# LSTM bias in the input weights, end states kept in SBUF, input product one group later

## The edit

The bias row (length 1024, b_ih + b_hh, scaled) is no longer added by a matmul of ones against bf16 pieces. In the setup TensorE sums the columns of the scaled input weights, VectorE takes that sum from the bias and adds 1/256 of the rest to each row of the weights, and the turned x gets +1 on its way out of PSUM. The end states are copied inside SBUF by VectorE in place of two DMA stores and two loads. TensorE no longer stands still at the transition for the copies of the shifted states; VectorE and ScalarE make these later, inside turn 33. `x_product` comes after group 7 in place of group 6.

```diff
@@ vector, setup
-                follow(v.tensor_copy(pieces, gates[:, :]), 3)
-                v.tensor_scalar(xp[:, :], pieces, ident[:, 0:1], None, ALU.mult)
-                follow(v.tensor_tensor(gates[:, :], gates[:, :], pieces, ALU.subtract), 4)
-                follow(v.tensor_copy(pieces, gates[:, :]), 5)
-                v.scalar_tensor_tensor(out=xp[:, :], in0=pieces, scalar=ident[:, 1:2], in1=xp[:, :], op0=ALU.mult, op1=ALU.add)
-                follow(v.tensor_tensor(gates[:, :], gates[:, :], pieces, ALU.subtract), 6)
-                follow(v.tensor_copy(pieces, gates[:, :]), 7)
-                v.scalar_tensor_tensor(out=bias[:, :], in0=pieces, scalar=ident[:, 2:3], in1=xp[:, :], op0=ALU.mult, op1=ALU.add)
+                dve.wait_ge(row_sum_mm, 1)
+                follow(v.tensor_tensor(gates[:, :], gates[:, :], ps_gg[:, :], ALU.subtract), 3)
+                for k in range(KD):
+                    v.scalar_tensor_tensor(out=wih[:, k, :], in0=gates[:, :], scalar=1.0 / D, in1=wih[:, k, :],
+                                           op0=ALU.mult, op1=ALU.add).then_inc(bias_step, 1)
@@ tensor, setup
+                pe.wait_ge(wih_scaled, 2)
+                for h in range(2):
+                    for k in range(KD):
+                        last = nc.tensor.matmul(ps_g[h], ones, wih[:, k, h * HALF:(h + 1) * HALF], start=k == 0, stop=k == KD - 1)
+                last.then_inc(row_sum_mm, 1)
@@ scalar, x_turned
-                    nc.scalar.copy(xnT[:, :, :].rearrange("p k q -> p (k q)"), ps_x[:, 0:D]).then_inc(xnT_ready, 1)
+                    nc.scalar.activation(xnT[:, :, :].rearrange("p k q -> p (k q)"), ps_x[:, 0:D], ACT.Identity,
+                                         bias=ONE, scale=1.0).then_inc(xnT_ready, 1)
@@ scalar, turn
+                    if isinstance(n, int) and n == WARM + 1:
+                        act.wait_ge(shift_mm, 1)
+                        nc.scalar.copy(hT[:, :, :].rearrange("p k q -> p (k q)"), ps_h[:, 0:D]).then_inc(shifted_h, 1)
@@ scalar, transition
-                    act.wait_ge(h_ready, WARM)
-                    act.dma_start(end_dram[0], h2[:, :]).then_inc(end_stored, 16)
-                    act.dma_start(end_dram[1], c2[:, :]).then_inc(end_stored, 16)
-                    act.wait_ge(shift_mm, 1)
-                    nc.scalar.copy(hT[:, :, :].rearrange("p k q -> p (k q)"), ps_h[:, 0:D]).then_inc(shifted_h, 1)
+                    pass
@@ vector, turn, ahead of new_cell
+                    if isinstance(n, int) and n == WARM + 1:
+                        dve.wait_ge(shift_mm, 1)
+                        v.tensor_copy(c2[:, :], ps_x[:, D:2 * D]).then_inc(shifted, 1)
+                        dve.wait_ge(shifted, 1)
@@ vector, transition
-                    dve.wait_ge(end_stored, 32)
-                    dve.wait_ge(shift_mm, 1)
-                    v.tensor_copy(c2[:, :], ps_x[:, D:2 * D]).then_inc(shifted, 1)
+                    dve.wait_ge(h_ready, WARM)
+                    v.tensor_copy(ends[:, 0, :], h2[:, :])
+                    v.tensor_copy(ends[:, 1, :], c2[:, :])
@@ tensor, x_product
-                    nc.tensor.matmul(ps_g[h], ones_b[:, :], bias[:, h * HALF:(h + 1) * HALF], start=True, stop=False)
                     for k in range(KD):
-                        last = nc.tensor.matmul(ps_g[h], xnT[:, k, :], wih[:, k, h * HALF:(h + 1) * HALF], start=False, stop=k == KD - 1)
+                        last = nc.tensor.matmul(ps_g[h], xnT[:, k, :], wih[:, k, h * HALF:(h + 1) * HALF], start=k == 0, stop=k == KD - 1)
@@ tensor, turn
-                        if prev and j == 6:
+                        if prev and j == 7:
                             x_product(m, 0)
                             x_product(m, 1)
                         if prev and j == 9:
+                            if isinstance(n, int) and n == WARM + 1:
+                                pe.wait_ge(shifted_h, 1)
                             h_product(m)
@@ tensor, transition
-                    pe.wait_ge(shifted, 1)
-                    pe.wait_ge(shifted_h, 1)
@@ sync, last stage
-                sp.dma_start(x_in[:, 0, :], end_dram[0]).then_inc(end_in, 16)
-                sp.dma_start(x_in[:, 1, :], end_dram[1]).then_inc(end_in, 16)
-                sp.wait_ge(end_in, 32)
```

More of the change, by code:

```diff
@@ L66, in adj_ffn_kernel @@
     x1_dram = nc.dram_tensor("x1_dram", [P, L, D], F32, kind="Internal").ap()
-    end_dram = nc.dram_tensor("end_dram", [2, P, D], F32, kind="Internal").ap()
     base_dram = nc.dram_tensor("base_dram", [P, L, D], F32, kind="Internal").ap()
@@ L91, in adj_ffn_kernel @@
         whh = sb("whh", [P, KD, G4])
-        bias = sb("bias", [P, G4], BF16)
+        ends = sb("ends", [P, 2, D])
         xp = sb("xp", [P, G4])
@@ L118, in adj_ffn_kernel @@
         spread = sb("spread", [P, SETS, SETS])
-        ones_b = sb("ones_b", [P, P], BF16)
         flag = sb("flag", [P, 2], I32)
@@ L141, in adj_ffn_kernel @@
         TOP = col(56, SETS)
+        ONE = col(53)
         x_all = wh
@@ L162, in adj_ffn_kernel @@
         st_out = w1[:, :].rearrange("p (a b) -> p a b", a=2)
-        pieces = other[:, 3072:3072 + G4 // 2].bitcast(BF16)
         BACK = 4
@@ L187, in adj_ffn_kernel @@
         bias_step, table_step = sem("bias_step"), sem("table_step")
+        wih_scaled, row_sum_mm = sem("wih_scaled"), sem("row_sum_mm")
         wa_ready, part_ready = sem("wa_ready"), sem("part_ready")
@@ L261, in _ @@
                 nc.gpsimd.memset(BIG, 1e30).then_inc(consts, 1)
-                nc.gpsimd.memset(ones_b[:, :], 1.0).then_inc(consts, 1)
+                nc.gpsimd.memset(ONE, 1.0).then_inc(consts, 1)
                 nc.gpsimd.memset(wh[:, :, D:D + 1], 1.0).then_inc(consts, 1)
@@ L346, in _ @@
                         if scale * f != 1.0:
-                            nc.vector.tensor_scalar(t[:, :, lo:hi], t[:, :, lo:hi], scale * f, None, ALU.mult)
+                            nc.vector.tensor_scalar(t[:, :, lo:hi], t[:, :, lo:hi], scale * f, None, ALU.mult).then_inc(wih_scaled, 1)
                 nc.vector.tensor_scalar(wl[:, :, :], wl[:, :, :], 0.5, None, ALU.mult)
@@ L380, in _ @@
                 dve.wait_ge(cs_mm, 1)
-                nc.vector.tensor_copy(csum[:, :], ps_g[0][:, 0:D])
+                nc.vector.tensor_copy(csum[:, :], ps_o[0][:, 0:D])
             @block.tensor
@@ L420, in _ @@
                 last.then_inc(stT_mm, 1)
+                pe.wait_ge(wih_scaled, 2)
[3 more added lines that the diff above has]
+                last.then_inc(row_sum_mm, 1)
                 pe.wait_ge(part_ready, L + 1)
-                nc.tensor.matmul(ps_g[0][:, 0:D], ones, part_sum, start=True, stop=True).then_inc(cs_mm, 1)
+                nc.tensor.matmul(ps_o[0][:, 0:D], ones, part_sum, start=True, stop=True).then_inc(cs_mm, 1)
         xi_loaded = [sem("xi_loaded0"), sem("xi_loaded1")]
@@ L443, in adj_ffn_kernel @@
         shift_mm, shifted, shifted_h = sem("shift_mm"), sem("shifted"), sem("shifted_h")
-        shift_made, end_stored = sem("shift_made"), sem("end_stored")
+        shift_made = sem("shift_made")
         x1_free, x1_added = sem("x1_free"), sem("x1_added")
@@ L1019, in adj_ffn_kernel @@
         last_added = sem("last_added")
-        bases_back, end_in, tables = sem("bases_back"), sem("end_in"), sem("tables")
+        bases_back, tables = sem("bases_back"), sem("tables")
         parts = [(0, 2 * D), (2 * D, 3 * D), (3 * D, G4)]
@@ L1207, in _ @@
                 v = nc.vector
-                v.tensor_tensor(x_in[:, 0, :], x_in[:, 0, :], h2[:, :], ALU.subtract)
-                v.tensor_tensor(x_in[:, 1, :], x_in[:, 1, :], c2[:, :], ALU.subtract).then_inc(differ, 1)
+                v.tensor_tensor(ends[:, 0, :], ends[:, 0, :], h2[:, :], ALU.subtract)
+                v.tensor_tensor(ends[:, 1, :], ends[:, 1, :], c2[:, :], ALU.subtract).then_inc(differ, 1)
                 dve.wait_ge(differ, 1)
-                v.tensor_reduce(out=DMX[:, 0:1], in_=x_in[:, :, :], axis=AX.XY, op=ALU.max,
+                v.tensor_reduce(out=DMX[:, 0:1], in_=ends[:, :, :], axis=AX.XY, op=ALU.max,
                                 apply_absolute_value=True).then_inc(differ, 1)
```

## What the kernel has to compute

```python
def _L0_gnn_ref(h, adj, W, a):
    Wh = h @ W
    e = leaky_relu(Wh @ a[:Fout] + (Wh @ a[Fout:]).T, 0.2)
    e = e * mask + NEG * (1.0 - mask)
    return elu(softmax(e, axis=1) @ Wh)

x_proj = einsum('btd,gd->btg', x, W_ih) + b_ih + b_hh
def step(carry, xp):
    h, c = carry
    i, f, g, o = split(xp + h @ W_hh.T, 4)
    c = sigmoid(f) * c + sigmoid(i) * tanh(g)
    h = sigmoid(o) * tanh(c)
    return ((h, c), h)

x = x + _L0_gnn_ref(_layernorm(x), adj, W, a)
x = x + _L0_ffn_ref(_layernorm(x)[None], ...)[0]   # LSTM, then gated prefix and suffix sums
```

## The kernel as it stood

| what | before |
|---|---|
| time, median of 3 | 2838.76 us |
| the profiled execution, its time and its span | 2837.51 us, 2835.8 us |
| PE, DVE, ACT busy share of the span | 93%, 83%, 74% |
| a warm turn (PE line 969 at 1327.12 and 1363.62) | 36.50 us |
| a main turn (PE line 969 at 1522.10 and 1559.67) | 37.57 us |
| 1400 to 1800 us: PE, DVE, ACT busy | 396.08, 361.03, 330.18 us |
| from the start of the bias product to that of the product behind it | 1537.71 to 1537.94 us |
| setup: last load of `s_perm` issued; loads of `s_perm`, median to landing | 131.56 us; 4.4 us |

### One profiled run, no edit

One profiled execution on the slowest core, in us unless ns is written; L12 is line 12 of the kernel. 1 busy time (PEld: TensorE's weight loads), 2 busy tenths in 40 slices (PEclk: granted clock), 3 DMA queues, 4 the chain that ended last, 5 costly groups with the idle time before them and its releaser, 6 DMA issues. The chain is left out here.

```text
span 2835.8 us, 40648 instructions
## 1 busy us (share of the span) xinstructions
PE 2632.5 (93%) x11024; PEld 1995.3 (70%) x11024; DVE 2349.3 (83%) x3395; ACT 2089.0 (74%) x3107; POOL 431.0 (15%) x634
## 2 busy tenths in 40 slices
PE   4669999999999999999899999999999999987993
PEld 3557777777777777777677777777777777764662
DVE  4589999999999999999789999989999999853444
ACT  2488888888888888888788888888888888832331
POOL 3400000000000000000011111111111111223552
PEclk9879999999999999999999999999999999998996
DMA  9135555555555555555555555555555555512334
GB/s 253 33 92 141 141 139 136 135 133 133 134 133 134 133 135 140 141 133 141 136 131 131 130 133 144 135 144 142 135 130 130 130 135 143 137 61 74 117 122 137
DMA packets 107491, 371.10 MB, mean 131 GB/s; under 512 B 24512, under 2 KB 58304, under 8 KB 74560
## 3 DMA queue, kind: packets, MB, share of 16 engines
q1 hardware_dynamic: 91392, 320.35, 47.3%
q0 software_dynamic: 13824, 46.15, 4.2%
q10 hardware_dynamic: 2240, 4.20, 0.5%
HBM read 315.76 MB, written 54.85 MB: 131 GB/s over the span
## 5 line engine op out<-in xcount | busy, mean ns | idle before, releaser
L929 PE MATMUL ps_o<-wh,turnd 128*128 128x257 f32 x8192 | 1849.3, 381 | 23.4 <-DVE turnd L776 14.4
L929 PEld LDWEIGHTS ps_o<-wh,turnd 128*128 128x128 f32 x8192 | 1537.3, 190 | 296.1 <-issue 60.3
L637 ACT ACTIVATE ex<-raw,small 128x512 f32<-128x512 f32 x1024 | 678.0, 710 | 285.1 <-DVE small L762 285.1
L769 DVE TENSOR_TENSOR raw<-ex,raw 128x1024 f32<-128x1024 f32 x512 | 613.1, 1218 | 124.2 <-ACT raw L641 118.2
L641 ACT ACTIVATE raw<-raw,small 128x512 f32<-128x512 f32 x1024 | 676.1, 708 | 0.0
L739 DVE CUSTOM_DVE_ANT_0 raw<-t_sb,raw 128x2048 f32<-128x2048 f32 x256 | 583.3, 2279 | 60.0 <-ACT raw L627 53.2
L776 DVE STREAM_TRANSPOSE turnd<-raw 128x2048 f32<-128x2048 f32 x256 | 589.6, 2304 | 2.5 <-PE ps_o L929 2.4
L627 ACT ACTIVATE raw<-raw,small 128x2048 f32<-128x2048 f32 x256 | 503.6, 1992 | 74.6 <-DMA raw<-adj 58.6
L951 PE MATMUL ps_g<-wih,xnT 128*128 128x512 f32 x512 | 241.5, 594 | 0.0
L960 PE MATMUL ps_g<-whh,hT 128*128 128x512 f32 x512 | 230.2, 592 | 1.2 <-ACT xp L658 1.2
L538 POOL TENSOR_TENSOR small<-small 128x1 f32<-128x1 f32 x64 | 44.2, 691 | 916.7 <-DVE small L818 916.7
(11 more groups left out here) (176 smaller groups left out, 1836.0 us busy)
## 6 DMA issues: line engine op xcount, KB each, us to landing
raw<-adj SPq DMA_DIRECT2D x1024, 256.0 KB, 8.8
xp_dram<-xp POOLq DMA_DIRECT2D x64, 512.0 KB, 2.9
raw<-xp_dram SPq DMA_DIRECT2D x32, 512.0 KB, 3.5
wh<-x SPq DMA_DIRECT2D x32, 256.0 KB, 11.0
x_in<-x SPq DMA_DIRECT2D x64, 128.0 KB, 5.7
x_dram<-x POOLq DMA_DIRECT2D x64, 128.0 KB, 2.0
out<-wh SPq DMA_DIRECT2D x8, 1024.0 KB, 7.8
base_dram<-base POOLq DMA_DIRECT2D x32, 128.0 KB, 2.0
```

The lines of the kernel that those rows point to most:

```text
L637: nc.scalar.activation(ex[:, h, g % 2, :], raw[:, u, g, c * W:(c + 1) * W], ACT.Exp, bias=BOUND1[u][:, g:g + 1], scale=1.0)
L769: v.tensor_tensor(both, ex[:, h, :, :], both, ALU.max).then_inc(merged, 1)
L929: last = nc.tensor.matmul(ps_o[u][:, 0:D + 1], turnd[:, c % 2, b * P:(b + 1) * P], wh[:, c * BQ + b, 0:D + 1], start=c == 0 and b == 0, st ...
```

## On the chip

About level: a run takes 0.49% less time than it did.

The changed kernel takes 2823.87 us (median of 5 runs, 2823.34 to 2825.61) against 2838.64 us (5 runs, 2837.12 to 2839.19). The ratio is 0.9951 with a 95% interval of 0.9937 to 0.9964, so the change is faster by 14.8 us, or 0.5%. In a second comparison the same two kernels took 2823.64 and 2837.11 us, ratio 0.995 (0.9933 to 0.9967).

What follows compares the result with a forecast made beforehand. VectorE and ScalarE were taken to close each turn, with TensorE off the path despite being 93% busy. 2838.8 - 7.3 (transition) - 1.7 (setup) - 0.4 (tail) = 2829.4 us, range 2824.5 to 2833.5.

Steps and rivals of the forecast that it cites:

- The turns gain nothing: 64 turns: VectorE and ScalarE alone close each 37.6 us turn, so removing bias matmuls (0.4 us a turn) gains 0.
- The later input product is hidden: In each turn: input product ends about 1 us later, its ScalarE copy still inside 5.00 us of idle time.
- The transition, 7.3 us: Between warm and main turns: VectorE's 7.66 us stand for DMA stores goes, two copies (about 0.5 us) come; gain 7.3 us.
- The setup, 1.7 us: Setup: three operations replace VectorE's 7.85 us bias chain, but s_perm loads landing at about 136.4 us end it; gain 1.7 us.
- The last turn, 0.4 us: Tail of the kernel: perhaps 0.4 us gained.
- The strongest way to the other side: 64 turns: later input product delays ScalarE's in-order program 0.2 us each, time ends at 2842 us; slower given 0.02.

## Review

### Why the prediction was nearly right, and what it mis-sized

**Main cause.** The kernel became 14.8 us faster (2838.64 to 2823.87 us) mainly because VectorE no longer stands 7.7 us at the transition (the place between the warm and the main turns) for two DMA stores of the end states. With the old transition alone put back into the changed kernel it took 2832.14 us, 9.45 us more than the changed kernel with its input product back after group 6 on the same chip, and the trace showed the wait of VectorE for the store again, 7.5 us. The second source is the setup: from the first store of `t_line` to the first mask it takes 11.5 to 11.8 us in the traces with the folded bias and 15.05 us in all three traces without it. That kernel with the folded bias and the old transition took 3.9 us less than the kernel before on its chip, which fits the 3.3 us of the setup and 0.4 us of the last turn.

**The turns gain nothing: right.** The prediction said that VectorE and ScalarE close the turn between them in 37.6 us and that TensorE, busy 93%, is a follower. The kernel before with only its bias matmuls left out took 2836.7 us against 2836.08 us on the same chip, ratio 1.0002 (0.9993 to 1.0012), with turns of 37.56 us. It also said that TensorE would arrive about 0.7 us earlier at the matmul of the bounds and stand there. In the changed kernel it stands 0.29 us for the transposed quarter and 0.39 us for the spread, 0.7 us together; the first of these two waits was not foreseen. The Trainium skill, Perfetto Trace Analysis, section Identifying the Most-Contended Engine, says that matmul busy share is not a good measure of how close TensorE is to its limit, and that its headroom should be judged by the share of its peak that is reached and by weight-load busy share. The profile agrees: weight loads are 70%, below VectorE's 83%, and it is VectorE's chain that counts. But a share alone would still not tell that ScalarE, at 74%, holds 13.2 us of every turn's 37.6 us.

**The later input product is hidden: right.** With the product alone put back from group 7 to group 6 the kernel took 2822.69 us, 13.4 us less than the kernel before on the same chip, the same gain within the noise.

**The transition, 7.3 us: right in kind, too small.** The prediction took VectorE's idle time of 7.66 us less the two copies (by its own figures 7.2 us; it wrote 7.3) and put what the stand does to TensorE at nothing. From the last h of the warm turns to a late h of the main turns the four traces with the old transition need 1098.3 to 1099.6 us, mean 1099.07, and the four with the new one 1089.7 to 1090.5 us, mean 1090.03, so the gain is 9.0 us. The term missed 1.7 us. TensorE stood 8.90 us, and behind the stand it was slow. These are rows of the kernel before: the stand, the same 48 matmuls four turns later at full speed, and the busy time from 1374 to 1378 us, with the granted clock behind the five engines:

```profile
1375.52 12.16 PE L929 MATMUL ps_o<-wh,turnd 128*128 128x257 f32 x48 [8.90 <-DVE c L913]
...
1524.73 10.70 PE L929 MATMUL ps_o<-wh,turnd 128*128 128x257 f32 x48
```
```profile
1374.00:1378.00 4.00, 2.48 (x6) 2.02 (x7) 2.82 (x9) 0.95 (x3) 0.00 (x0) 0.50 0.02 5
```

The granted clock read 1.00 before the stand and 0.50 behind it, which is the level of 1.2 GHz, and the 48 matmuls took 1.5 us longer. In the second trace of the kernel before they took 13.35 us, in the two other traces with the old transition 13.55 and 13.74 us; the clock read 0.50 there too, and 1.00 all through the transition and the turn behind it in all four traces with the new transition. So TensorE came late to the matmul of the bounds, and VectorE had to wait for it there, in the kernel before:

```profile
1397.15 0.17 DVE L752 TENSOR_REDUCE small<-ps_t 128x4 f32<-128x16 f32 x1 [1.20 <-PE ps_t L936]
...
1405.97 2.31 DVE L776 STREAM_TRANSPOSE turnd<-raw 128x2048 f32<-128x2048 f32 x1 [0.55 <-PE ps_o L929]
```

In the second trace of that kernel the first of these waits is 2.39 us. The amounts close: TensorE stood 8.90 - 7.66 = 1.24 us longer than VectorE and lost 12.16 - 10.70 = 1.46 us to the clock, and VectorE waited 1.20 us, so TensorE's lead was 1.50 us; the second trace gives 9.00 - 7.75 + 13.35 - 10.70 - 2.39 = 1.51 us. Without the slower matmuls the 1.24 us would have stayed inside the lead. This is worked out from the traces; no run kept the clock up through the stand.

The copies of the shifted states, made later, are not what brought this: with these copies alone put back at the transition the kernel took 2823.72 us against 2823.64 us of the changed one. TensorE stood 1.90 us there, its clock stayed at 1.00, and the trace shows a cost of about 0.5 us.

**The setup, 1.7 us: right in kind, too small.** The prediction took the landing of the last load of `s_perm` as 4.4 us after its issue, the median over all of these loads, and so as the new end at 136.4 us. The setup before ended at 138.8 us, so its own figures give 2.4 us; it counted 1.7 us and did not say why. The traces give 3.3 us: 15.05 us against a mean of 11.73 us. In the changed kernel the setup ends 131.82 - 128.10 = 3.7 us after the issue began. On the times of before that is 131.56 + 3.7 = 135.3 us, a gain of 3.5 us. That the loads, and not VectorE, would end the setup holds in two of the five traces with the folded bias, with VectorE done 1.0 and 1.2 us ahead. In the other three VectorE stands 1.02 us for the column sums and ends the setup itself, which then takes 11.81 us. What differs is the matmuls that make the sums: eight of them take 3.70 us in those two traces and 5.40 us in the three others, each time after TensorE was idle for 1.5 us.

**The last turn, 0.4 us: right.** The prediction counted 0.4 us less for the tail, where no VectorE work covers the bias matmuls. The h of the last turn comes 30.87 and 30.88 us after the one before it in the two traces of the kernel before, and 30.44 us in all six traces without the bias matmuls. The whole stretch around it, to the end, is 375.0 to 376.2 us in the traces of either transition and scatters more than that.

**The time, 2829.4 us in a range of 2824.5 to 2833.5 us: the direction was right, and the median of 2823.87 us lies 0.6 us below the range.** The mis-sized terms give 1.7 + 1.6 = 3.3 us of the 5.5 us by which the forecast was too high. The terms as the traces give them, 9.0, 3.3 and 0.4 us, make 12.7 us of the 14.8 us. About 2 us are left over, which is inside the interval of the measured gain (10.2 to 17.9 us); in two other comparisons the gain was 13.4 us (with the product after group 6) and 13.5 us, which leaves less than 1 us. The two profiled executions differ by luck in just such an amount: TensorE's granted clock fell to 0.56 and 0.58 in two short stretches of the setup in the one and in none of the other, and the setup of the kernel before reached its first store 3.5 us later for it. A second trace of each kernel had it the other way round, 119.79 us for the kernel before without a fall at these places and 124.23 us for the changed kernel with two. How often it falls in the timed runs was not traced, so that this is the source of the rest is argued and not shown: luck, as far as is known. The strongest way to the other side, that the later input product holds up ScalarE's program by 0.2 us in each turn, did not happen: in one turn of the changed kernel ScalarE's copy of the input product began at 1527.23 us, and ScalarE then stood idle for VectorE, 4.82 us, until 1533.07 us.

### What to carry to other kernels

A busy share of 93% does not make an engine the one that sets the time. Follow one turn from an operation back to itself and add up the links; an engine that is in none of them can lose work for nothing, and its saved time shows up as a wait. A wait that occurs once is easily overlooked in such a kernel and was worth more here than an operation removed 128 times: look for a long hole in every engine, and price what it does to the engines that stand with it: the lead that they lose, and the granted clock that TensorE comes out with. Where a store only keeps a copy of something for a later comparison, let the next writer wait for an on-chip copy, not for the store.

### What the runs showed of the hardware that was not expected

**A 128 KB store took 10.5 us to land while 4 MB of loads were under way.** DMA issues of the kernel before between 1350 and 1380 us, with KB each and median us to landing, and after them the busy time of the engines, then clock, DMA share and GB/s, while the stores were out:

```profile
end_dram<-h ACTq DMA_DIRECT2D x1, 128.0 KB, 9.9
end_dram<-c ACTq DMA_DIRECT2D x1, 128.0 KB, 10.5
```
```profile
1362.00:1366.00 4.00, 4.00 (x23) 3.50 (x22) 3.07 (x4) 3.15 (x4) 0.00 (x0) 1.00 1.04 242
1366.00:1370.00 4.00, 0.62 (x4) 0.22 (x2) 1.38 (x2) 2.27 (x2) 0.00 (x0) 1.00 1.00 233
1370.00:1374.00 4.00, 0.00 (x0) 0.00 (x0) 0.00 (x0) 0.00 (x0) 0.00 (x0) 0.71 0.94 248
```

The 16 loads of the next adjacency block, 4 MB, had been issued from 1354.07 us on, and the DMA engines were full until about 1374 us, 4 us of it with all compute engines idle. The store of `x_dram`, of the same size but issued by GpSimd, has a median of 2.0 us. The end stores came from ScalarE and the loads from SyncE. That the loads held the stores up is read from this; no run moved the loads. The Trainium skill, DMA: Bandwidth & Descriptors, section Issuing engines are not separate DMA queues, says that DMAs started by ScalarE, SyncE or GpSimd all run on the same 16 DMA engines and interleave. The trace agrees: stores from an engine that issued nothing else at that time landed only when the loads were nearly through.

**TensorE's clock falls in some executions of the same program and not in others.** In the setup of the kernel before TensorE idles 1.9 us for VectorE at about 70 us in both traces. In one the granted clock then read 0.56 over 3 us, so that it was at its lower level, 1.2 GHz, for most of them, and in the other 1.00. Each fall costs 1.7 to 1.9 us here (first store at 121.92 us with one, at 120.2 us in the mean with none, at 123.8 and 124.2 us with two). After the stand of 8.9 to 9.1 us at the old transition it read 0.50 in all four traces. The Trainium skill, TensorE: Matmul & The Clock Gate, section What's actually happening, says that the unit that sets the clock looks at activity in windows that run free of the kernel's start. The eight traces agree in so far as the program alone does not decide whether the clock falls after the shorter stand.
